# Token turns before row turns, gate products inside two norms, and attention constants loaded ahead of a norm

**Trace summary.** The page is one execution under the profiler, slowest core; times in us unless marked ns, Lnnn a source line. Parts: engine busy times, 40 slices in busy tenths (PEclk is TensorE's granted clock), DMA queues, the critical chain, the costliest instruction groups (busy, mean ns, idle before and its releaser), DMA issues. The chain is left out here.

```text
span 2474.9 us, 54822 instructions
## 1 busy us (share of the span) xinstructions
PE 2166.9 (88%) x22198; PEld 1495.8 (60%) x22198; DVE 1841.7 (74%) x2608; ACT 1677.1 (68%) x2642; POOL 586.1 (24%) x262
## 2 busy tenths in 40 slices
PE   6589999999999999998747867779499999999998
PEld 3454444444444434443235756655389999999998
DVE  3448888989888998987556346663588888888887
ACT  3478888888888888887732343330477777777776
POOL 0125444454444544544200011330000000000000
PEclk9589999999999999999858979999599999999999
DMA  5188777787777777777410000000222222222220
GB/s 174 53 226 225 198 207 218 227 225 196 216 225 214 226 216 204 222 217 201 110 43 1 2 10 2 1 23 2 108 76 72 72 72 72 72 72 73 72 72 20
DMA packets 113317, 305.63 MB, mean 123 GB/s; under 512 B 20479, under 2 KB 57465, under 8 KB 112554
## 3 DMA queue, kind: packets, MB, share of 16 engines
q1 hardware_dynamic: 113066, 302.13, 41.8%
HBM read 169.11 MB, written 80.65 MB: 101 GB/s over the span
## 5 line engine op out<-in xcount | busy, mean ns | idle before, releaser
L727 ACT ACTIVATE la_hid<-ps,la_b 128x904 f32<-128x904 f32 (+1 forms) x480 | 451.5, 989 | 120.9 <-PE ps L579 120.2
L1679 PE MATMUL ps<-ls_xm,ls_w_in_parts 128*128 128x226 f16 x3072 | 467.5, 261 | 12.6 <-DVE ls_xm L1760 8.3
L1687 PE MATMUL ps<-ls_state_parts,ls_w_rec_parts 128*128 128x226 f16 x2976 | 448.0, 259 | 0.0
L1706 ACT ACTIVATE ls_gates<-ps,ls_bias 128x226 f32<-128x226 f32 x768 | 301.6, 446 | 127.3 <-PE ps L1687 127.2
L579 PE MATMUL ps<-la_pairs,la_w 32*64 32x452 f32 x3584 | 335.4, 600 | 26.3 <-ACT la_hid L727 23.1
L1679 PEld LDWEIGHTS ps<-ls_xm,ls_w_in_parts 128*128 128x128 f16 x3072 | 294.4, 97 | 22.5 <-issue 8.6
L1687 PEld LDWEIGHTS ps<-ls_state_parts,ls_w_rec_parts 128*128 128x128 f16 x2976 | 285.2, 96 | 6.3
L592 PE MATMUL ps<-la_hid,la_w 128*32 128x452 f32 x1856 | 255.6, 587 | 1.0 <-ACT la_opened L733 1.0
L553 POOL TENSOR_TENSOR la_P<-la_S,la_top 113x904 f32<-113x904 f32 x64 | 153.3, 2396 | 268.5 <-DVE la_top L840 268.5
L541 POOL TENSOR_TENSOR la_P<-la_P,la_inv 113x904 f32<-113x904 f32 x64 | 153.6, 2419 | 192.1 <-DVE la_inv L819 192.1
L579 PEld LDWEIGHTS ps<-la_pairs,la_w 32*64 32x64 f32 x3584 | 78.6, 135 | 197.2 <-issue 115.7
(11 more groups left out here) (294 smaller groups left out, 4315.3 us busy)
## 6 DMA issues: line engine op xcount, KB each, us to landing
la_pairs<-la_maps SPq DMA_DIRECT2D x224, 452.0 KB, 6.0
la_gate<-la_opened SPq DMA_DIRECT2D x448, 113.0 KB, 3.4
ls_w_all<-ls_weights SPq DMA_DIRECT2D x32, 904.0 KB, 4.1
la_maps<-la_ST SPq DMA_DIRECT2D x32, 791.0 KB
la_maps<-la_S SPq DMA_DIRECT2D x32, 791.0 KB
ls_m_all<-ls_masks SPq DMA_DIRECT2D x32, 456.0 KB, 3.6
la_maps<-la_Cr SPq DMA_DIRECT2D x32, 395.5 KB
la_maps<-la_Cl SPq DMA_DIRECT2D x32, 395.5 KB
```

Of the source, the lines that this page charges most:

```text
L727: act.activation(hid[:, u % 4, 0:n], ps[:, bank:bank + n, 0:HALF], ACT.Gelu_apprx_tanh, bias=b1[:])\
L1679: mm = pe.matmul(out_j, w_in_parts[:, w, e, j, :], xm[:, t % 2, e, :, x, 0:N], start=((w, x) == PASSES[0]), stop=(t == 0 and (w, x) == PAS ...
L1687: mm = pe.matmul(out_j, w_rec_parts[:, w, e, j, :], state_parts[:, x, e], start=False, stop=((w, x) == PASSES[-1]))
L1706: return act.activation(dst, ps[:, n % 3 * 2 + j // 2, j % 2 * 256:j % 2 * 256 + C], ACT.Tanh if j == 3 else ACT.Sigmoid, bias=bias[:, e, ...
```

**Starting point.**

- median of 3 runs: 2491.34 us (2479.07 to 2497.41)
- the profiled execution's time / its span: 2476.66 / 2474.9 us
- front stage, first matmul to last copy of `hT`: 14.76 to 82.3 us
- ScalarE table loads in the front: 24.47 and 26.29 us, 1.28 us each
- ScalarE copies of one norm group (L177): 2 x 0.55 us, ready every 3.8 us
- norm of expert choice: last copy to `hT` begins: 1283.99 us
- VectorE memsets behind it (L1166, L1167): 1285.52 to 1287.92 us
- 11 constant loads of relative attention issued: 1432.89 to 1438.64 us
- TensorE idle ahead of its first product: 13.75 us
- two LSTM weight loads issued ahead of its norm: 1735.38 to 1736.2 us
- three router loads issued after that norm: 1756.03 to 1757.4 us
- ScalarE splits of `hT` and weights (L1721 to L1725), then a table load: 1756.06 to 1767.61 us
- `ls_late` (L1834), the start of the second mask: 1781.89 us
- granted TensorE clock, 1275 to 1298 us: 0.50 of full speed

**Reference program.**

```python
h = concat([tok(x), txt], axis=1)                      # (32, 113, 128)
h = h + logic_attention(layernorm(h))
h = h + expert_choice(layernorm(h))   # S = softmax(x @ Wg), top-k tokens for each of 8 experts
h = h + relative_attention(layernorm(h))  # q, k, v = x @ W + b; out @ Wo + bo
h = h + lstm_experts(layernorm(h))    # logits = x @ router_w + router_b, top 2 of 8 experts, LSTM over 32 steps
```

**Modification.** In `front`, all transposes of tokens come ahead of those of rows, ScalarE copies the rows of a group one group later, its function table is loaded at the start, and the three small constants have a semaphore of their own. In `norm_and_turn`, the router products of a bank follow the transposes two banks later and lie in the free end of the bank they came from; VectorE reads them from eight banks in one view. Relative attention issues its 11 loads in a block ahead of its norm, and GpSimd's addition of the output bias waits for the query bias. The LSTM router's three loads are issued ahead of its norm, and half of one memset is left out, the other half moved down.

```diff
        .then_inc(scale_ready, 1)
-def norm_and_turn(nc, name, h, hT, ps, ident, eps, hn=None):
+def scores_of(ps):
+
+    return ps[0:N, :, 4 * N:4 * N + 32].rearrange("p k (i e) -> p k i e", e=8)
+
+
+def norm_and_turn(nc, name, h, hT, ps, ident, eps, hn=None, gate=None, gate_in=None, gate_count=0):
+
     M, G, BY_ACT = 8, B // 8, 6
     BY_DVE = M - BY_ACT
...
             @block.tensor
             def _(pe):
+                def gate_products(k):
+                    if k == 0:
+                        pe.wait_ge(gate_in, gate_count)
+                    pe.wait_ge(s["moved"], k + 1)
+                    for i in range(4):
+                        mm = pe.matmul(ps[0:N, k, 4 * N + 8 * i:4 * N + 8 * i + 8], hT[:, 4 * k + i, :], gate[:],
+                                       start=True, stop=True)
+                    mm.then_inc(s["gated"], 1)
+
                 for g in range(G):
                     for i in range(M):
                         b = M * g + i
...
                         tr = pe.transpose(ps[:, b // 4, (b % 4) * N:(b % 4 + 1) * N], hn[:, b, :], ident[0:N, 0:N])
                         if b % 4 == 3:
                             tr.then_inc(s["turned"], 1)
+                            if gate is not None and b // 4 >= 2:
+                                gate_products(b // 4 - 2)
+                if gate is not None:
+                    gate_products(2 * G - 2)
+                    gate_products(2 * G - 1)
+                    pe.wait_ge(s["gated"], 2 * G)
             @block.scalar
             def _(act):
...
                         sp.dma_start(w_main[:], dram["tok_w_main"]).then_inc(s["weights_in"], 16)
                     sp.dma_start(xh[:, :, images(g)], dram["x_h"][:, :, images(g)]).then_inc(x_in[g], 16)
                     if g == 0:
-                        sp.dma_start(bias[:], dram["tok_bias"]).then_inc(s["weights_in"], 16)
-                        sp.dma_start(gain[:], dram["tok_gain"].partition_broadcast(NT)).then_inc(s["weights_in"], 16)
-                        sp.dma_start(shift[:], dram["tok_shift"].partition_broadcast(NT)).then_inc(s["weights_in"], 16)
+                        sp.dma_start(bias[:], dram["tok_bias"]).then_inc(s["small_in"], 16)
+                        sp.dma_start(gain[:], dram["tok_gain"].partition_broadcast(NT)).then_inc(s["small_in"], 16)
+                        sp.dma_start(shift[:], dram["tok_shift"].partition_broadcast(NT)).then_inc(s["small_in"], 16)
                     sp.dma_start(h[NT:N, images(g), :], dram["txt"][images(g)].rearrange("b t d -> t b d")).then_inc(txt_in[g], 16)
                 for tile, name in next_loads:
                     sp.dma_start(tile[:], dram[name]).then_inc(next_in, 16)
...
                             tr = pe.transpose(ps[:, 6 + half, i % 4 * N:(i % 4 + 1) * N], hn[:, g % 2, i, :], ident[0:N, 0:N])
                         tr.then_inc(s["row_turned"], 1)
-                pe.wait_ge(s["weights_in"], 96)
+                pe.wait_ge(s["weights_in"], 48)
                 for g in range(G):
                     pe.wait_ge(x_in[g], 32)
                     after(pe, s["tokT_ready"], g - 1)
...
                     if g:
                         turn_tokens(g - 1)
                     embed(g, range(3, 12))
-                    if g >= 2:
-                        turn_rows(g - 2)
+                turn_rows(0)
                 turn_tokens(G - 1)
-                turn_rows(G - 2)
-                turn_rows(G - 1)
+                for g in range(1, G):
+                    turn_rows(g)
             @block.scalar
             def _(act):
...
                         act.activation(hT[:, b:b + 4, :], ps[:, 6 + half, 0:4 * N].rearrange("p (b n) -> p b n", n=N),
                                        ACT.Copy).then_inc(s["hT_ready"], 1)
-                act.wait_ge(s["weights_in"], 96)
+                act.preload_act_table_set("sqrt_and_others")
+                act.wait_ge(s["small_in"], 48)
                 move_tokens(0)
                 for g in range(G):
                     root(g, tok_ln, NT, "tok_var", "tok_std")
...
                     if g:
                         root(g - 1, row_ln, N, "row_var", "row_std")
                         norm_rows(g - 1)
-                        move_rows(g - 1)
+                    if g >= 2:
+                        move_rows(g - 2)
                 root(G - 1, row_ln, N, "row_var", "row_std")
+                move_rows(G - 2)
                 norm_rows(G - 1)
                 move_rows(G - 1)
                 act.wait_ge(s["hT_ready"], 2 * G)
...
         w1, b1 = sb("w1", [D, E, F]), sb("b1", [128, E, 2])
         w2, b2 = sb("w2", [128, E, 2, D]), sb("b2", [128, E, D])
         place_no = sb("place_no", [N, PLACES])
-        consts_in = ph.sem("consts_in")
+        consts_in, gate_in = ph.sem("consts_in"), ph.sem("gate_in")
         with ph.block() as block:
             @block.sync
             def _(sp):
-                sp.dma_start(w_gate[:], dram["ec_w_gate"]).then_inc(consts_in, 16)
+                sp.dma_start(w_gate[:], dram["ec_w_gate"]).then_inc(gate_in, 16)
                 sp.dma_start(place_no[:], dram["ec_place_no"].partition_broadcast(N)).then_inc(consts_in, 16)
                 sp.dma_start(b1[:], dram["ec_b1"]).then_inc(consts_in, 16)
                 sp.dma_start(w1[:], dram["ec_w1"]).then_inc(consts_in, 16)
                 sp.dma_start(w2[:], dram["ec_w2"]).then_inc(consts_in, 16)
                 sp.dma_start(b2[:].rearrange("p e d -> p (e d)"), dram["ec_b2"].partition_broadcast(128)).then_inc(consts_in, 16)
-        norm_and_turn(nc, "ec_norm", h, hT, ps, ident, eps, hn)
+        norm_and_turn(nc, "ec_norm", h, hT, ps, ident, eps, hn, w_gate, gate_in, 16)
         gate, place = sb("gate", [N, B, E]), sb("place", [N, B, E])
         peak, total, inv = sb("peak", [N, B]), sb("total", [N, B]), sb("inv", [N, B])
...
                                            start=(e == 0), stop=(e == E - 1))
                     mm.then_inc(s["put_back"], 1)
-                pe.wait_ge(consts_in, 96)
-                for b in range(B):
-                    mm = pe.matmul(ps[0:N, 0, b * E:(b + 1) * E], hT[:, b, :], w_gate[:], start=True, stop=True)
-                mm.then_inc(s["scores_made"], 1)
+                pe.wait_ge(consts_in, 80)
                 pe.wait_ge(s["gate_ready"], 1)
                 for k in range(2):
                     tr = pe.transpose(ps[:, 1, k * N:(k + 1) * N], gate[:, k * HALF:(k + 1) * HALF, :].rearrange("p b e -> p (b e)"),
...
                 steps.done(dve.memset(ones[:], 1.0))
                 dve.memset(hid[:], 0.0).then_inc(s["hid_zero"], 1)
-                dve.wait_ge(s["scores_made"], 1)
-                scores = ps[0:N, 0, 0:B * E].rearrange("p (b e) -> p b e", e=E)
-                steps.done(dve.tensor_reduce(peak[:], scores, AX_X, ALU.max))
-                dve.tensor_tensor(gate[:], scores, peak[:].unsqueeze(2).broadcast_to(wide), ALU.subtract).then_inc(s["shifted"], 1)
+                scores, by_bank = scores_of(ps), peak[:].rearrange("p (k i) -> p k i", i=4)
+                steps.done(dve.tensor_reduce(by_bank, scores, AX_X, ALU.max))
+                dve.tensor_tensor(gate[:].rearrange("p (k i) e -> p k i e", i=4), scores,
+                                  by_bank.unsqueeze(3).broadcast_to([N, B // 4, 4, E]), ALU.subtract).then_inc(s["shifted"], 1)
                 dve.wait_ge(s["raised"], 1)
                 steps.done(dve.tensor_reduce(total[:], gate[:], AX_X, ALU.add))
                 steps.done(dve.reciprocal(inv[:], total[:]))
...
     with Phase(nc, "ra") as ph:
         sb = ph.sb
+        w_q, w_k, w_v, w_out = (sb(n, [D, D]) for n in ("w_q", "w_k", "w_v", "w_out"))
+        b_q, b_k, b_v, b_out = sb("b_q", [D, 1]), sb("b_k", [D, 1]), sb("b_v", [N, D]), sb("b_out", [N, D])
+        rel_k, q_scale, q_bias = sb("rel_k", [D, J]), sb("q_scale", [D, 2]), sb("q_bias", [D, 2])
+        half_mask = sb("half_mask", [D, 2])
+        loads = [(w_q, "ra_w_q"), (w_k, "ra_w_k"), (w_v, "ra_w_v"), (w_out, "ra_w_out"), (b_q, "ra_b_q"), (b_k, "ra_b_k"),
+                 (rel_k, "ra_rel_k"), (q_scale, "ra_q_scale"), (half_mask, "ra_half_mask")]
+        rows = [(b_v, "ra_b_v"), (b_out, "ra_b_out")]
+        ALL_IN = 16 * (len(loads) + len(rows))
+        consts_in = ph.sem("consts_in")
+        with ph.block() as block:
+            @block.sync
+            def _(sp):
+                for tile, name in loads:
+                    sp.dma_start(tile[:], dram[name]).then_inc(consts_in, 16)
+                for tile, name in rows:
+                    sp.dma_start(tile[:], dram[name].partition_broadcast(N)).then_inc(consts_in, 16)
+
+        norm_and_turn(nc, "ra_norm", h, hT, ps, ident, eps)
+
         weights = sb("weights", [N, H, B, N])
         q_room = sb("q_room", [128, 2 * B * N])
         k_room = sb("k_room", [128, 4 * G4 * B])
         V = sb("V", [N, B, D])
```

(63 more changed lines are left out.)

**After the run.** Faster: a run takes 0.68% less time than it did.

| | before | after |
|---|---|---|
| median of 15 runs each | 2489.33 us (2474.1 to 2497.41) | 2468.44 us (2464.08 to 2481.19) |
| profiled execution's time / span | 2476.66 / 2474.9 us | 2470.31 / 2468.2 us |

The ratio is 0.9932, with an interval of 0.991 to 0.9955: 0.7% faster. The two profiled spans differ by 6.7 us only, though the joints, the stretches between one stage's work and the next's that the change edits, gained far more. Where it went is read from the first instructions on a few tiles (lengths in us, from the timelines): `la_q` belongs to logic attention, `ec_peak` is expert choice's first reading of its router products, `ec_weighted` comes later in that stage, and `ls_xm` is the first masked input of the LSTM. The far scores are the products of relative attention's queries with `ra_rel_k`; the near scores follow them.

A forecast was written before the change was run, and what follows sets the result against it. Stages are serial, so each joint counts alone: 10 us front, 2 to 3 expert choice, 4 to 5 LSTM, about 10 relative attention. Sum 27 us from 2491; likeliest median put at 2461 us, range 2445 to 2479.

The forecast's parts named there:

- three outcomes: Whole kernel: faster by over 1% (chance 0.58), within 1% (0.39), slower by over 1% (0.03).
- Token turns ahead of row turns: Front: third group's turns about 6 us sooner, fourth group some 3 us more, table loads over 1 us: 10 us off.
- Router products in the norms: Expert choice and LSTM norms: products moved into the norm; 2 to 3 us and 4 to 5 us off.
- The 7.7: Norm with router products: of 12.3 us of products standing alone, 7.7 us come back after delays and leftover products.
- strongest way to a slower result: Products lengthen both norms by 12.3 us, token order only moves ScalarE's waits, 7.2 us of issues stay unpaid: about 2498 us.
- Constants ahead of the norm and the bias first: Relative attention: 13.75 us wait nearly goes, 5.75 us of issuing stands bare, freed bias saves 2.52 us: about 10 us off.
- The sum: All joints together: 27 us off a median of 2491 us.
- The base of the forecast: Start at median 2491 us; profiled execution and lowest run some 12 us below it, so likeliest median 2461 us.

**Why the prediction came out right, and what it left out.**

The prediction was a median of 2461 us, within 2445 to 2479; the measured one was 2468.44 us, 0.7% faster than before by the ratio (0.9932, 0.991 to 0.9955). The most likely of its three outcomes, over 1% faster, did not come. The main cause of the measured size: the joints between the stages gained 29.3 us, and a fall of TensorE's granted clock in relative attention took 23.4 us of it in the profiled execution. The prediction had no term for the clock; that the median still fell in its range owes something to luck, as the kernel before pays the same fall in some of its executions.

- **Token turns ahead of row turns, 10 us forecast.** 11.5 us measured, up to the first instruction that writes logic attention's queries. Turning the third group's tokens began at 41.73 us in place of 50.48, 8.75 us sooner where about 6 from the order and over 1 from the table loads were forecast, and the fourth group's at 50.24 in place of 63.30.
- **Router products in the norms, 7.7 of 12.3 us given back; 2 to 3 us off expert choice and 4 to 5 off the LSTM stage.** The 7.7 is a slip: the forecast's own terms, 3 x 1.2 us of delay and 4 us left over, give back 4.7 of 12.3, and only with 4.7 do the 2 to 3 us behind VectorE's 2.4 us of memsets come out. Measured from the norm's start, expert choice's last router product ended 6.3 us sooner (25.5 against 31.8 us), 1.5 us of it because a barrier that stood ahead of the products now stands behind them; 3.4 us of barrier and memsets then stood bare, and 2.9 us were left. In the LSTM stage it was 6.5 us from the norm's start on, less 2.3 us ahead of it, where three more loads are issued (forecast 1.4): 4.2 us. The last copy of expert choice's norm began 3.2 us later from the norm's start (21.1 against 18.0 us; forecast 3.6), and 4.59 us of products were left behind it (forecast 4). ScalarE's splits of `hT` and weights were the limit in the LSTM stage, as forecast: the second mask starts right behind them. The strongest way to a slower result, norms longer by all 12.3 us, did not come.
- **Constants ahead of the norm and the bias first, 10 us.** 15.6 us measured from the norm's start to the first far score, less 4.9 us ahead of the norm, where the issues stand bare (forecast 5.75): 10.7 us. The query bias, which VectorE computes, took 8.90 us beside GpSimd's addition before and 0.23 us ahead of it after; the wait that the slow bias cost TensorE was put at 2.5 us. From the first projection to the first far score it was 23.1 us in place of 26.5 before; with the slow bias put back in the changed kernel 28.1 us, of which 3.1 us was the wait, and TensorE's granted clock was also at 0.50 for some 3.4 us within it. So the bias was worth 3 to 5 us.
- **The sum, 27 us.** 29.3 us. Every joint's total was sized within 2 us.
- **The step that failed is one that was taken without a word: that a later stage runs as before when only its start moves.** Relative attention's far scores, 904 products of the queries with a table, 32 rows by 64 columns each, took 42.0 us at a granted clock of 0.52 in place of 26.7 us at 1.00, and the stretch behind them 219.2 in place of 211.1 us: 23.4 us. No instruction of either was changed. Three profiles of the changed kernel show it. With the pause of 1.47 us ahead of the far scores filled with four thrown-away products, they took 26.6 us again in both profiles, and the median on the same chip was 2455.0 (4 runs) in place of 2469.03 us (10 runs). With the slow bias put back alone they took 27.5 us in the one profile, and the median of 4 runs was 2456.63 us, below the changed kernel's with all its gains. With the early loads undone as well they took 26.7 us in the profile, but the median of 10 runs was 2474.06 us.
- **The base of the forecast.** 2491 less 27 is 2464 us; the forecast went 3 us lower, to 2461, as the profiled execution and the lowest run lay some 12 us below the median. That execution was one in which the clock held in the far scores; another of the same kernel took 2496.64 us, with far scores of 41.5 us. So the kernel before pays the fall in some executions, and the changed one paid it in all three profiled: that explains the 6.7 us left of 29.3 between the first two profiles. It also fits the 20.9 us between medians, but how often either kernel pays it was not counted. With the pause filled in both kernels the medians, on different chips, differ by 27.4 us (2481.98 and 2454.57), near the forecast sum but uncertain by over 10 us.

The Trainium skill, on its page "TensorE: Matmul & The Clock Gate", section "What's actually happening", says that "the default state is throttled, and activity releases the throttle". The projections agree: the changed kernel started them at 1422.6 us at 1.2 GHz and had 2.4 GHz by 1427.5. The far scores do not: TensorE was busy for 38.00 of 38.00 us at 0.50 of full clock in an execution of the kernel before.

Left open: why the changed kernel enters the far scores so that the clock falls in all three profiles. The pause alone does not decide: the kernel before has the same 1.47 us and fell in one profile of two, and the two variants with the slow bias put back have it too and held. From the rise of the clock to the first far score it was 18.2, 18.9 and 17.9 us in the three profiles of the changed kernel (all fell), 20.6 (held) and 21.0 us (fell) in the two of the kernel before. In the two variants with the slow bias the clock fell and rose once more within the projections, and the last rise was some 13 us ahead of the far scores. In the filled kernel it was 19.3 and 19.5 us, as the fill also moves the far scores; a delay of the same length without products was not tried. What of this decides is not shown.

**What to carry to other kernels.**

Add up a change joint by joint, but read the granted clock of the stage behind each joint too: here a stage of many small products ran at either level, and what stood in the few microseconds ahead of it was worth 14.0 us between medians. Where the times of one kernel spread over 20 us, a single profile is one case of several: look up which before moving the forecast to it. A cheap test of such a stage is to fill the pause ahead of it with products that are thrown away.

**What the runs showed of the hardware.**

- TensorE stayed at half clock while busy without a gap: some 40 of 42 us in the changed kernel, 38.00 of 38.00 us in one execution of the kernel before, with products of 32 rows by 64 columns. The same products stayed at full clock for 26.7 us in other executions. In the four profiles with the fall it came 1.4 to 2.7 us behind the first of them; in the six others it didn't come before the last.
- 3.20 us of discarded products in place of a 1.47 us pause made the kernel 14.0 us faster (medians of 2455.0 and 2469.03 us on one chip).
- A VectorE instruction on 128x2 elements took 8.90 us beside an addition of 8.83 us on GpSimd that had started 0.05 us later, and 0.23 us ahead of it. Putting that right made the stretch from the norm to the far scores 42.5 us in place of 47.5, and the gain was then lost to the clock.
